# An LSTM layer with residual: the first 64 steps of x in eight per-batch transfers from ScalarE's queue, and the first evacuations at other places

## The edit

The four block transfers of x on SyncE's queue go. In their place ScalarE issues eight transfers, one per batch, each into 16 partitions with the rows of all four blocks. VectorE evacuates chunks 0 and 1 ahead of Wh's third reduction instead of behind it, and chunks 2 and 3 behind the scale of Wh instead of among its steps.

```diff
@@ sync
             sp.dma_start(h0_rows[:, :], h0).then_inc(s_small_in, 16)
-            for blk in range(SCALED):
-                load_x(blk, s_x_first)
             for k in range(K):
                 sp.dma_start(wx_raw[:, k, :], wx[k * P:(k + 1) * P, :]).then_inc(s_wx_in[k], 16)
@@ scalar
+            for n in range(N):
+                act.dma_start(x_rows[n * ST:(n + 1) * ST, 0:SCALED, :],
+                              x[n, 0:SCALED * ST, :].rearrange("(s t) d -> t s d", t=ST)).then_inc(s_x_first, 16)
             act.wait_ge(s_consts, 4)
             nc.scalar.activation(proj_tmp[:, 2:3], ident[:, 0:1], ACT.Tanh)
@@ vector
-            dve.wait_ge(s_x_first, 16 * SCALED)
+            dve.wait_ge(s_x_first, 16 * N)
             chain(most_of(x_most[:, :], x_rows[:, 0:SCALED, :], AX.X))
@@ vector
             w_most(WH, 1, wh_raw, s_wh_in)
-            w_most(WH, 2, wh_raw, s_wh_in)
             dve.wait_ge(s_bias_rows, 1)
             for chunk in range(2):
                 evacuate_first(chunk)
+            w_most(WH, 2, wh_raw, s_wh_in)
             chain(w_most(WH, 3, wh_raw, s_wh_in))
             w_whole(WH)
-            evacuate_first(2)
             power_of(2)
-            evacuate_first(3)
             chain(scale_of(2, WH, WH + 1))
             nc.vector.tensor_scalar(unit[:, :], ...)
             nc.vector.tensor_scalar(seed_unit[:, :], ...).then_inc(s_scales, 1)
             nc.vector.scalar_tensor_tensor(h0_unit[:, :], ...).then_inc(s_h0_unit, 1)
+            for chunk in range(2, QUADS):
+                evacuate_first(chunk)
```

## What the kernel has to compute

```python
xW = jnp.einsum('ntd,dg->ntg', x, Wx) + b          # (8, 512, 2048)
def step(carry, xw_t):
    prev_h, prev_c = carry
    a = xw_t + prev_h @ Wh
    i, f, o = (jax.nn.sigmoid(a[:, n*Hd:(n+1)*Hd]) for n in range(3))
    g = jnp.tanh(a[:, 3 * Hd:])
    next_c = f * prev_c + i * g
    next_h = o * jnp.tanh(next_c)
    return ((next_h, next_c), next_h)
# from h0 = cond_1024 and c0 = 0, over the 512 steps
return x + hs
```

## Where the time went without the edit

| what | us |
|---|---|
| median of 3 runs | 1961.91 (1961.16 to 1962.65) |
| the profiled execution's own time | 1964.48 |
| its span | 1962.7 |
| VectorE's first reduction of x begins | 13.09 |
| the first evacuation begins | 46.64 |
| h0's product is added to the seeds | 68.47 |
| PE busy, whole span | 1439.0 (73%) |
| DVE busy, whole span | 1404.1 (72%) |

### One profiled run, no edit

How to read it: one execution, slowest core, us unless ns; L and a number is a source line. 1 busy time by engine, 2 the same in 40 slices (tenths; PEclk the granted TensorE clock), 3 DMA queues, 4 the chain that set the end, 5 groups by cost and what they waited for, 6 DMA issues and landing times.

```text
span 1962.7 us, 156978 instructions
## 1 busy us (share of the span) xinstructions
PE 1439.0 (73%) x67598; PEld 1096.9 (56%) x67598; DVE 1404.1 (72%) x7858; ACT 946.7 (48%) x3846; POOL 1.2 (0%) x9
## 2 busy tenths in 40 slices
PE   3577777777777777777777777777777777777764
PEld 1455555555555555555555555555555555555554
DVE  7567777777777777777777777777777777776665
ACT  3344444444544544445445444444444444444444
POOL 0000000000000000000000000000000000000000
PEclk9799999999999999999999999999999999999999
DMA  7211111111111211111111111111111111111110
GB/s 262 80 35 44 40 46 43 52 45 43 43 43 43 53 43 43 43 43 44 52 43 46 40 37 42 44 37 44 37 37 46 40 37 47 36 35 49 39 28 11
DMA packets 79681, 93.78 MB, mean 48 GB/s; under 512 B 4760, under 2 KB 70296, under 8 KB 78496
## 3 DMA queue, kind: packets, MB, share of 16 engines
q1 hardware_dynamic: 79648, 93.36, 17.5%
HBM read 17.84 MB, written 8.39 MB: 13 GB/s over the span
## 4 chain that ended last, share of the span: by engine, by line
PE 52%; DVE 33%; ACT 7%; issue 6%; DMA 1%; SPq 1%; DVEq 0%; ACTq 0%
PE rec L348 52%; DVE products L766 9%; DVE turned L751 8%; ACT gates L523 7%; DVE summed L758 4%; DVE h_win L789 4%; DVE h_win L781 2%; DVE gates L774 2%; DVE h_now L782 2%; SPq L270 1%; DVE most_parts L647 1%; DVE wx_lo L591 0%; DMA x_rows<-in_x_dram 0%; DMA seeds<-staged 0%; DVE x_most L647 0%
## 5 line engine op out<-in xcount | busy, mean ns | idle before, releaser
L348 PE MATMUL rec<-wh_parts,h_win 128*32 128x128 f16 x65536 | 1013.3, 220 | 476.1 <-DVE h_win L789 467.4
L348 PEld LDWEIGHTS rec<-wh_parts,h_win 128*32 128x32 f16 x65536 | 937.6, 97 | 653.0 <-issue 649.0
L523 ACT ACTIVATE gates<-summed 128x64 f32<-128x64 f32 x1024 | 262.4, 256 | 512.1 <-DVE summed L758 512.1
L751 DVE STREAM_TRANSPOSE turned<-rec 128x128 f32<-128x128 f32 x1024 | 324.6, 317 | 162.6 <-PE rec L348 113.4
L537 ACT ACTIVATE b_raw_then_rows<-h_win 128x64 f16 (+1 forms) x512 | 249.0, 486 | 319.8 <-DVE h_win L789 319.5
L766 DVE SCALAR_TENSOR_TENSOR products<-gates 128x48 f32<-128x48 f32 x1024 | 208.7, 204 | 121.0 <-ACT gates L523 121.0
L481 ACT ACTIVATE rec<-seeds 128x128 f32 (+1 forms) x1026 | 273.0, 266 | 7.3 <-DVE seeds L742 7.3
L529 ACT ACTIVATE tanh_c<-gates 128x16 f32<-128x16 f32 x1024 | 212.1, 207 | 131.6 <-DVE gates L774 131.6
L758 DVE TENSOR_TENSOR summed<-turned 128x64 f32<-128x64 f32 x1024 | 228.6, 223 | 17.4
L781 DVE TENSOR_TENSOR h_win<-products,tanh_c 128x16 f16<-128x16 f32 x1024 | 180.1, 176 | 78.6 <-ACT tanh_c L529 73.8
L335 PE MATMUL p_proj<-wx_hi,xt_hi 128*128 (+1 forms) x500 | 195.8, 392 | 5.2 <-DVE wx_lo L591 5.2
(11 more groups left out here) (108 smaller groups left out, 355.3 us busy)
## 6 DMA issues: line engine op xcount, KB each, us to landing
seeds<-staged SPq DMA_DIRECT2D x512, 128.0 KB
x_rows<-in_x_dram SPq DMA_DIRECT2D x32, 256.0 KB
out_dram<-b_raw_then_rows SPq DMA_DIRECT2D x32, 256.0 KB
seeds<-in_L_cond_Wx_dram SPq DMA_DIRECT2D x4, 1024.0 KB, 14.0
seeds<-in_L_cond_Wh_dram SPq DMA_DIRECT2D x4, 1024.0 KB, 23.3
b_raw_then_rows<-in_L_cond_b_dram SPq DMA_DIRECT2D x1, 1024.0 KB, 18.3
h_rows<-in_cond_dram SPq DMA_DIRECT2D x1, 16.0 KB
```

Of the source, the lines that this page charges most:

```text
L348: m = nc.tensor.matmul(to[j * ROWS:(j + 1) * ROWS, :].rearrange("p (g f) -> p g f", g=GATES), window(win, k, q), by_gate(w)[:, k, :, q * C ...
L523: nc.scalar.activation(gates[cut][:, 0:GATES * GC], summed[cut][:, :], ACT.Tanh, scale=unit_reg).then_inc(s_gates[cut], 1)
L751: nc.vector.transpose(turned[u % 2][:, cut * GATES:(cut + 1) * GATES, :], rec[cut][:, 0:HALF].rearrange("p (g f) -> p g f", g=GATES)).then ...
```

## Timing with the edit

Slower: a run takes 0.7% more time than it did.

The kernel after took 1975.22 us (median of 6 runs, 1973.19 to 1977.5) against 1961.54 us for the kernel before (6 runs, 1960.35 to 1963.05): 13.7 us slower, ratio 1.007 with a 95% interval of 1.006 to 1.0081. The profiled execution of after took 1975.2 us, its span is 1973.4 us; the one of before took 1964.48 us with a span of 1962.7. So the two traces differ by 10.7 us, and the medians by 3 us more.

A forecast was written before the change was run, and what follows sets the result against it. Only setup, one long VectorE chain started by x's landing, was in play: 1.0 us from x and 1.4 us from the seeds, 2.4 us off 1961.91, gave 1959.5 us, range 1955.0 to 1966.0.

The forecast's parts named there:

- only setup is in play: Whole kernel: the change acts only before the 512 recurrent steps, at most a few microseconds of 1961.91.
- an x that lands later moves what follows by nearly the same: VectorE's setup chain: busy almost without a gap, so an earlier x moves most of what follows by the same amount.
- the old transfers use half of the engines: Loading of x: old transfers seem to use only half the engines, about 200 GB/s against over 400 afterwards.
- I take x to land at about 12 us: Start of setup: eight transfers on all engines, shared with Wx, land x at about 12 us, gaining 1 us.
- issues that end at 6.5 us: Issue of x: eight issues at the old pace, 2.83 us for four, end at about 6.5 us.
- data that lands 9 us behind them: Landing of x: the data landed last some 9 us behind the old last issue.
- The other side: Loading: x starved, landing with Wx near 17 us; 4 us lost less 1.4, about 1964.5 us; slower by over 0.2%: 0.15.
- "or more": Loading, slower case: more than about 1964.5 us if the bias and Wh starve x too; no size given.
- The 1.4 us for the evacuations: End of setup: seeds come in sooner, the h0 product ends at 67.0, so the seeds' lead falls to 1.4 us.
- 0.8 us later: h0 product on TensorE: ends at 67.0 in the old time, 0.8 us later, after VectorE's idling less a saved evacuation.
- The idle time ahead of the first evacuation: VectorE before the first evacuations: idles from about 44.5 to 45.85, until p_proj is ready.
- The 0.7 us set against it: VectorE ahead of Wh's scale: one evacuation fewer there saves 0.7 us.

## Afterwards

### Why the prediction was wrong

**The main cause.** x, whose reduction starts the chain of setup, was moved out of the queue in which it stood ahead of the weights into a queue of its own beside them. While the engines have work in both queues, the two take turns row by row: from 13 to 20 us of the kernel after, 205 packets (rows, and a few packets of 4 bytes) went through each queue, 0.33 MB of x and 1.55 MB of weights. So each 2 KB row of x let about one 8 KB row of a weight pass, x was reduced at 23.70 us instead of 13.09, and the product of h0 was added to the first step's seeds 10.3 us later (78.76 for 68.47). Runs show the cause from four sides. With the eight transfers in the old queue ahead of the weights x was there at 11.3 us and the kernel took 1963.21 us against 1961.47, no difference that shows (ratio 1.001, interval 0.9995 to 1.0025). With the old four transfers in ScalarE's queue it was there at 31.8 us, and the kernel took 1979.86 us. With the weights held until x had landed it was there at 10.5 us, in ScalarE's queue and in eight transfers, and the kernel took 1965.83 us. And with only Wx's rows cut from 8 KB to 2 KB it was there at 15.2 us, and the kernel took 1963.34 us. The last three times are of one run each, so there the argument rests on when x landed. The Trainium skill, "DMA: Bandwidth & Descriptors", section "Queues, rings and completion order", says that each DMA engine serves the queues that have work for it in turn, a packet at a time, and puts a packet at about 9 to 17 descriptors, each of which moves one run of bytes. The trace agrees on the turns, with 205 packets and 205, and differs on their length: single rows alternate in it, and the measurement decides.

**What was right.** That only setup is in play, and that an x that lands later moves what follows by nearly the same: 10.6 us at the reduction of x, 10.3 us at the add into the seeds, and the steps after it took 1894.6 us against 1894.2. An earlier x gives less: with the eight transfers in the old queue it came 1.8 us earlier than in the profile of before and the add only 0.6, as VectorE then waits 4.40 us for the seeds' transfers. Right too was that the old transfers use half of the engines: issued from ScalarE's queue, they show 544 packets, 512 rows and one more for each of 4 transfers on 8 engines, while the eight show 640, 512 rows and one more for each of 8 on 16. The Trainium skill has the rule in the same page, section "Why a DMA increments its semaphore by 16 and not by 1": a transfer is spread over the largest number of engines, up to 16, that divides the slowest dimension of both its sides. Here the old source has 8 batches outermost, the new one 16 steps, and the trace agrees with 8 and 16 engines.

**The step that failed: "I take x to land at about 12 us".** It saw that x shares the engines with Wx, but counted a gain for more engines and put the price of sharing at nothing. The two figures beside it, issues that end at 6.5 us and data that lands 9 us behind them, make 15.5 us; the 3.5 us taken off for the engines had no row. The issues ended earlier than that, at 4.95 us. But twice as many engines were worth little: alone on 16 of them, the eight transfers ran at 129 GB/s, 0.20 us of an engine for each packet, while the old four ran at 204 GB/s on 8, 0.08 us for each packet. x was there at 11.3 us, when the old four brought it at 11.7 to 13.1. The sharing cost 12.4 us, from 11.3 to 23.7.

**The other side was named and sized too small.** The prediction had x starved by the weights and landing with Wx near 17 us, for 1964.5 us. That sum let x finish when the bytes of x and Wx together had moved at 400 GB/s. What counts is x's 40 packets on each engine, at 0.546 us for each pair of a row of x and one of a weight while both queues have work: 21.9 us. The engines moved only about 270 GB/s in that mix, and with Wx most of the bias went ahead of x's last rows, 5.10 MB in SyncE's queue by 24 us; the prediction had the bias as an "or more" without a size.

**The 1.4 us for the evacuations didn't come.** The prediction took 1.4 us off because the first evacuations, made earlier, bring the seeds in before VectorE is ready, so that the add waits only for the product of h0 with Wh; that product was to be 0.8 us later (its terms, 1.35 us of idling less 0.7 saved, make 0.65). With the evacuations alone at their new places the kernel took 1962.61 us against 1961.47 (ratio 1.0003, interval 0.9992 to 1.0015). The seeds did come in time: the kernel after waits 1.21 us for the product at the add, and not for the seeds. But counted from the reduction of x the product ends at 54.94 us in the kernel after (77.60 + 1.04 - 23.70) and at 53.14 in the kernel before (65.18 + 1.05 - 13.09), so it was 1.8 us later. The idle time ahead of the first evacuation, 1.35 us in the prediction, was 1.68. The 0.7 us set against it for an evacuation that leaves the stretch of Wh's scale was nothing: from Wh's maxima to its scale VectorE takes 2.89 us (62.66 to 65.55) with two evacuations gone and 2.87 (50.26 to 53.13) before, as the waits for TensorE that they used to fill, 0.47 and 0.68 us, now stand empty.

**What stays open.** The two profiled executions differ by 10.7 us, the medians by 13.7. The profiled run of before took 1964.48 us, 2.9 us above the median of its six runs, x's landing varied between 11.7 and 13.1 us with the same loads in two traces, and the time from the add to the end varied from 1892.5 to 1894.9 us over the traces of all these kernels. That would be part of it, but only one run of each kernel has a trace. Why a 2 KB row takes 0.20 us of an engine in the eight transfers and 0.08 in the old four is not shown either, nor why the turns went 584 to 422, and not one to one, from 5 to 13 us of the run with Wx in 2 KB rows.

### What to carry to other kernels

A transfer that a long chain waits for belongs ahead of the bulk traffic in the same queue: here a second queue took away its place in the line and gave it about every second packet. Holding the bulk back until it has landed, or cutting the bulk's rows short, brought x in at 10.5 and 15.2 us instead of 23.7, but neither time was under that of the kernel before. When two queues share the engines, count packets and the size of the neighbour's rows, not bytes: 2 KB rows beside 8 KB rows got 0.33 MB to 1.55 MB. And such a transfer is worth checking by when it lands, not by how many engines it uses or how early it is issued.

### What the runs showed of the hardware that I had not expected

- Two queues with work on the same engines moved equal numbers of packets, 205 and 205 in 7 us, row by row in turn, with 0.33 MB in one and 1.55 MB in the other.
- Rows of 2 KB in eight transfers into 16 partitions each kept all 16 engines busy at only 129 GB/s (315 packets in 4 us), from either queue. The same rows in the old four transfers moved at 204 GB/s on 8 engines (206 packets in 2 us), and the rows of 8 KB, once x was in, at 422 GB/s (24 to 30 us of the kernel after).
- More engines didn't bring x sooner by more than the landing varies: 11.3 us on 16 engines, 11.7 and 13.1 on 8, each ahead of the weights in one queue.
